# One product per tile with a 132-column matrix for the first graph-attention layer's rows and scores

### Which function is being tuned?

```python
def _gat_layer(x, src, dst, ea, W, We, a_src, a_dst, a_edge, b, n):
    h = x @ W
    e = ea @ We
    s = (h @ a_src)[src] + (h @ a_dst)[dst] + e @ a_edge
    s = jax.nn.leaky_relu(s, NEG_SLOPE_ATT)
    smax = jax.ops.segment_max(s, dst, num_segments=n)
    ex = jnp.exp(s - jax.lax.stop_gradient(smax)[dst])
    denom = jax.ops.segment_sum(ex, dst, num_segments=n)
    alpha = ex / denom[dst]
    out = jax.ops.segment_sum(h[src] * alpha[:, None], dst, num_segments=n)
    return out + b

def _forward(...):
    ...
    x0 = _gat_layer(x, src, dst, ea, Ws[0], Wes[0], a_srcs[0], a_dsts[0], a_edges[0], biases[0], n)
    h = x0
    for i in range(MID):
        c = _gat_layer(h, ...)
        beta = math.log(THETA / (i + 1) + 1.0)
        h = (1.0 - ALPHA) * c + ALPHA * x0
        h = (1.0 - beta) * h + beta * (h @ mid_ws[i])
        h = jax.nn.leaky_relu(h, 0.01)
    return _gat_layer(h, ..., n)
```

### What does the change do?

The rows of the first attention layer for a group are no longer made from x0t. They come from the same transposed activations (yt) that the layer itself multiplies, one slot earlier, by four products with a matrix of 132 columns, `cat_w`: the layer's weights (128 columns), the second layer's two scores worked out through those weights (2 columns, made once), and the first layer's own two score vectors (2 columns). VectorE takes the result out of PSUM: two additions of a bias row `cat_b` (one per PSUM bank, 128x260 each) and one copy of the first layer's scores (128x8). The four narrow score products, ScalarE's copy of their result and ScalarE's copy of the rows (128x520) are gone. Both matrices are made once, ahead of the dense chain.

```diff
@@ once, ahead of the dense chain: tensor @@
+                pe.transpose(bank[1][:, 2 * D:3 * D], gat_w[:, 0, :], ident[:, :])
                 pe.transpose(bank[1][:, D:2 * D], chain_m[:, :], ident[:, :]).then_inc(p2d.h, 1)
+                pe.wait_ge(d2p.h, d2p.at(1))
+                pe.matmul(bank[2][:, 0:2], wqt[:, :], gat_s[:, 1, :], start=True, stop=True)
+                pe.matmul(bank[3][:, 0:2], wq[:, :], gat_s[:, 1, :], start=True, stop=True).then_inc(p2d.h, 1)
@@ once, ahead of the dense chain: vector @@
+                dve.tensor_copy(cat_w[:, 0:D], gat_w[:, 0, :])
+                dve.tensor_copy(cat_w[:, W:W + 2], gat_s[:, 0, :])
+                dve.tensor_copy(cat_b[:, 0:D], gat_b[:, 0, :])
+                dve.tensor_copy(wq[:, :], bank[0][:, 0:D])
+                go(dve.tensor_copy(wqt[:, :], bank[1][:, 2 * D:3 * D]))
+                dve.sem_inc(d2p.h, 1)
+                dve.wait_ge(p2d.h, p2d.at(2))
+                dve.tensor_copy(cat_w[:, D:W], bank[2][:, 0:2])
+                dve.tensor_copy(cat_b[:, D:W], bank[3][:, 0:2])
@@ dense chain: tensor @@
-                    def scores_0(q):
-
+                    def rows_0(q):
+
+                        pe.wait_ge(d_ht[OUT].h, d_ht[OUT].at(q + 1))
                         if q >= 1:
+                            pe.wait_ge(d_row[0].h, d_row[0].at(q))
                             pe.wait_ge(d_scr.h, d_scr.at(q))
-                        if q >= 2:
-                            pe.wait_ge(d_row[0].h, d_row[0].at(q - 1))
                         if q >= 4:
                             pe.wait_ge(d_row[2].h, d_row[2].at(q - 3))
-                        for j in range(GT):
-                            mm = pe.matmul(pair[0][:, 2 * W + 2 * j:2 * W + 2 * j + 2], yt[2][:, q % 2, j * D:(j + 1) * D],
-                                           gat_s[:, 0, :], start=True, stop=True)
-                        mm.then_inc(d_sc.h, 1)
+                        for k in range(GT):
+                            at = k // 2 * GT * D + k % 2 * (W + 2)
+                            mm = pe.matmul(pair[0][:, at:at + W + 2], yt[2][:, q % 2, k * D:(k + 1) * D], cat_w[:, :],
+                                           start=True, stop=True)
+                        mm.then_inc(d_nm[0].h, 1)
...
                     def rows(q, l):
 
-                        if l == 0:
-                            pe.wait_ge(d_x0.h, d_x0.at(q + 1))
-                            pe.wait_ge(d_scr.h, d_scr.at(min(q + 2, NGD)))
-                            if q >= 3:
-                                pe.wait_ge(d_row[2].h, d_row[2].at(q - 2))
-                        else:
-                            pe.wait_ge(d_h[l].h, d_h[l].at(q + 1))
+                        pe.wait_ge(d_h[l].h, d_h[l].at(q + 1))
                         if l == 1 and q >= 3:
                             pe.wait_ge(d_row[3].h, d_row[3].at(q - 2))
-                        if l >= 2:
-                            pe.wait_ge(d_row[l - 2].h, d_row[l - 2].at(min(q + 3, NGD)))
+                        if l == 2:
+                            pe.wait_ge(d_row[0].h, d_row[0].at(min(q + 4, NGD)))
+                            pe.wait_ge(d_scr.h, d_scr.at(min(q + 4, NGD)))
+                        if l == 3:
+                            pe.wait_ge(d_row[1].h, d_row[1].at(min(q + 3, NGD)))
                         if q >= 1:
                             pe.wait_ge(d_row[l].h, d_row[l].at(q))
-                        a = x0t[:, q % X0R, :] if l == 0 else hl[l][:, q % 2, :]
+                        a = hl[l][:, q % 2, :]
...
                         if has(n - 7):
                             layer_0(n - 7)
-                            scores_0(n - 7)
+                            rows_0(n - 7)
                         if has(n - 1):
                             product(n - 1, MEAN)
-                        if has(n - 8):
-                            rows(n - 8, 0)
@@ dense chain: scalar @@
                             if k == OUT:
-                                act.wait_ge(d_sc.h, d_sc.at(q - 1))
+                                act.wait_ge(d_nm[0].h, d_nm[0].at(q - 1))
...
                             bias_0(n - 7)
-                            scores_0(n - 7)
-                        if has(n - 8):
-                            lift_rows(n - 8, 0)
@@ dense chain: vector @@
+                    def take_0(q):
+
+                        dve.wait_ge(d_nm[0].h, d_nm[0].at(q + 1))
+                        if q >= 3:
+                            dve.wait_ge(put_t[0][q % 3].h, put_t[0][q % 3].at(16 * (q // 3)))
+                        v = pair[0][:, :].rearrange("p (b c) -> p b c", b=2)[:, :, 0:2 * (W + 2)]
+                        v = v.rearrange("p b (j w) -> p b j w", w=W + 2)
+                        for b in range(2):
+                            ins = dve.tensor_tensor(rows_o[0][:, q % 3, 2 * b:2 * b + 2, :], v[:, b, :, 0:W], bc(cat_b[:, :], 2),
+                                                    ALU.add)
+                        ins.then_inc(d_row[0].h, 1)
+                        dve.tensor_copy(y2[:, q % 3, :, D:W].rearrange("p (b j) s -> p b j s", b=2), v[:, :, :, W:W + 2])\
+                           .then_inc(d_scr.h, 1)
...
                         if has(n - 1):
                             residual(n - 1, MEAN)
+                        if has(n - 7):
+                            take_0(n - 7)
                         if n >= 2:
                             invert(n - 1)
```

More of the change, by code:

```diff
@@ L167, in gnn @@
         back_m = sb("back_m", [P, P])
+        cat_w = sb("cat_w", [P, W + 2])
+        cat_b = sb("cat_b", [P, W])
         fixo = sb("fixo", [P, D])
@@ L518, in _ @@
                 pe.transpose(bank[1][:, 0:D], gat_b[:, 4, :], ident[:, :])
+                pe.transpose(bank[1][:, 2 * D:3 * D], gat_w[:, 0, :], ident[:, :])
                 pe.transpose(bank[1][:, D:2 * D], chain_m[:, :], ident[:, :]).then_inc(p2d.h, 1)
+                pe.wait_ge(d2p.h, d2p.at(1))
+                pe.matmul(bank[2][:, 0:2], wqt[:, :], gat_s[:, 1, :], start=True, stop=True)
+                pe.matmul(bank[3][:, 0:2], wq[:, :], gat_s[:, 1, :], start=True, stop=True).then_inc(p2d.h, 1)
             @block.vector
             def _(dve):
+                go = Chain(dve, dve_s)
                 for l in range(1, LAYERS):
@@ L533, in _ @@
                 dve.tensor_scalar(back_m[:, :], bank[1][:, D:2 * D], has_fix[:, 0:1], None, ALU.mult)
-        p2d.base += 1
+                dve.tensor_copy(cat_w[:, 0:D], gat_w[:, 0, :])
[7 more added lines that the diff above has]
+                dve.tensor_copy(cat_b[:, D:W], bank[3][:, 0:2])
+                dve_s.total = go.total
+        dve_s.base += dve_s.total
+        d2p.base += 1
+        p2d.base += 2
         x = t["x"]
@@ L1451, in dense_chain @@
             d_h = [None] + [sem(f"d_h{l}") for l in (1, 2, 3)]
-            d_max, d_sc, d_scr = sem("d_max"), sem("d_sc"), sem("d_scr")
+            d_max, d_scr = sem("d_max"), sem("d_scr")
             d_var, d_std, d_fac = sem("d_var"), sem("d_std"), sem("d_fac")
@@ L1692, in bias_0 @@
                            .then_inc(d_x0.h, 1)
[L1694 to L1698, removed]
                     def bias(q, l):
@@ L1867, in dense_chain @@
             each = [d_x0, *d_th, *d_ht, *d_res, *d_add, *d_mm, *d_nrm, *d_fm, *d_nm, *d_row, *d_w[1:], *d_h[1:], d_max,
-                    d_sc, d_scr]
+                    d_scr]
             for s in each:
```

### Where does the old version spend its time?

One profiled execution on the slowest core, in us unless ns is written; L12 is line 12 of the kernel. 1 busy time (PEld: TensorE's weight loads), 2 busy tenths in 40 slices (PEclk: granted clock), 3 DMA queues, 4 the chain that ended last, 5 costly groups with the idle time before them and its releaser, 6 DMA issues. The chain is left out here.

```text
span 14419.7 us, 187861 instructions
## 1 busy us (share of the span) xinstructions
PE 9249.4 (64%) x50850; PEld 7047.3 (49%) x50850; DVE 8937.1 (62%) x29335; ACT 6666.9 (46%) x15824; POOL 7108.4 (49%) x6482
## 2 busy tenths in 40 slices
PE   0566116666667779999999967746655465655840
PEld 0565116666665557777777755524433343333420
DVE  3788128877885556666666644435547687877940
ACT  0444015544545656666666644424435454444333
POOL 1777576646650012222222233347637676676757
PEclk9899558878779999999999988878778888888765
DMA  1555235545447863333333333323326565555642
GB/s 37 179 189 178 79 110 164 163 135 166 162 150 224 262 199 133 134 136 132 135 135 134 130 108 106 100 75 97 92 70 191 166 183 149 164 168 149 182 120 82
DMA packets 1073925, 2043.01 MB, mean 142 GB/s; under 512 B 179270, under 2 KB 338342, under 8 KB 1069182
## 3 DMA queue, kind: packets, MB, share of 16 engines
q1 hardware_dynamic: 897214, 1684.01, 35.1%
q0 software_dynamic: 175680, 347.00, 9.9%
HBM read 1063.76 MB, written 982.31 MB: 142 GB/s over the span
## 5 line engine op out<-in xcount | busy, mean ns | idle before, releaser
L2511 POOL DMA_INDIRECT grows<-gat_tab,new_i x1568 | 1701.7, 1085 | 827.8 <-issue 503.4
L1773 DVE SCALAR_TENSOR_TENSOR hl<-wt 128x512 f32<-128x512 f32 x588 | 524.7, 892 | 1143.8 <-ACT wt L1704 1143.8
L1526 POOL TENSOR_TENSOR res<-y,norm_rows 128x512 f32<-128x512 f32 x196 | 248.7, 1269 | 1996.9 <-ACT y L1728 1996.9
L2016 POOL DMA_INDIRECT grows<-tab_y,new_i x784 | 761.4, 971 | 863.2 <-DVEq L2310 470.0
L2611 PE MATMUL pair<-turn_w,h_b 128*128 128x130 f32 x3144 | 504.5, 309 | 651.5 <-DVE h_b L2790 579.7
L749 PE MATMUL bank<-sage_r,s_ht 128*128 128x128 f32 x4704 | 689.9, 293 | 298.6 <-DVE s_out L1020 133.8
L638 POOL TENSOR_TENSOR acc_p<-acc_p,s_out 128x512 f32<-128x512 f32 x392 | 592.6, 1512 | 524.1 <-DVE s_out L1024 518.5
L759 PE MATMUL bank<-ident,s_y 128*128 128x128 f32 x1179 | 269.6, 369 | 885.7 <-ACT s_y L846 884.2
L1728 ACT ACTIVATE y<-uo,mvs 128x128 f32<-128x128 f32 x1568 | 646.6, 485 | 409.1 <-DVE mvs L1827 409.1
L825 ACT ACTIVATE s_ht<-bank,bn_col 128x512 f32<-128x512 f32 x392 | 304.6, 777 | 1136.7 <-PE bank L741 1134.5
L1526 POOL TENSOR_TENSOR res<-yin,norm_rows 128x512 f32<-128x512 f32 x196 | 332.8, 1699 | 995.0 <-DMA yin<-tab_y 992.4
(11 more groups left out here) (485 smaller groups left out, 31405.8 us busy)
## 6 DMA issues: line engine op xcount, KB each, us to landing
gat_tab<-rows_o SPq DMA_DIRECT2D x776, 260.0 KB, 2.6
gat_tab<-eo SPq DMA_DIRECT2D x392, 260.0 KB, 2.8
spare<-gat_tab SPq DMA_DIRECT2D x392, 260.0 KB
sage_tab<-s_out SPq DMA_DIRECT2D x388, 256.0 KB
spare<-own_x SPq DMA_DIRECT2D x294, 256.0 KB, 2.7
zin<-sage_tab SPq DMA_DIRECT2D x146, 512.0 KB, 4.6
tab_y<-sk_yo SPq DMA_DIRECT2D x146, 512.0 KB, 7.3
tab_y<-y SPq DMA_DIRECT2D x194, 260.0 KB, 2.3
```

What stands on the lines that cost most here:

```text
L1526: pool.tensor_tensor(res[k][:, q % RES[k]], a, bc(b, GT), ALU.add).then_inc(d_res[k].h, 1)
L2016: pool.indirect_dma_start(out=arow[:, c % ring, :], out_offset=None, in_=src_tab[:, :], in_offset=bass.IndirectOffsetOnAxis(ap=new_i[:, c: ...
L2511: pool.indirect_dma_start(out=grows[:, c % ring, :], out_offset=None, in_=tab[:, :], in_offset=bass.IndirectOffsetOnAxis(ap=new_i[:, c:c + ...
```

### How long did it take before?

| what | value |
|---|---|
| time before, median of 3 (lowest to highest) | 14436.55 us (14432.24 to 14463.47) |
| the profiled execution's own time | 14421.56 us |
| its span in the profile | 14419.7 us |
| PE busy (TensorE matmul) | 9249.4 us, 64% |
| PEld busy (TensorE weight load) | 7047.3 us, 49% |
| DVE busy (VectorE) | 8937.1 us, 62% |
| ACT busy (ScalarE) | 6666.9 us, 46% |
| POOL busy (GpSimd) | 7108.4 us, 49% |

### Did it help?

The kernel now needs 2.8% less time.

| kernel | median | lowest to highest |
|---|---|---|
| before | 14444.53 us | 14432.24 to 14463.47 |
| changed | 14044.24 us | 14014.65 to 14056.28 |

The ratio is 0.9719 with a 95% interval of 0.9699 to 0.9738: 400 us less, where 260 us less was forecast. Both medians are of four executions. The profiled execution of the changed kernel took 14056.28 us, its span is 14054.5 us.

What follows compares the result with a forecast made beforehand. The ScalarE and VectorE loop, about 14.0 us a slot, was to become the limit: 2.2 us lost, 0.9 us gained, about 1.35 us with low clock, over some 192 slots 260 us; 14436 - 260 = 14176 us, range 14110 to 14270 us.

Steps and rivals of the forecast that it cites:

- What fills a slot: Dense chain, 15.31 us slot: TensorE's work, about 13 us after, and the ScalarE-VectorE loop, about 14.0 us, becoming the limit.
- What the loop loses: ScalarE-VectorE loop, per slot: ScalarE's waits and copies of 1.27, 0.59, 0.22 and 0.16 us go, together 2.2 us.
- What the loop gains: ScalarE-VectorE loop, per slot: VectorE's additions at 0.42 us each and copy at 0.17 us, about 0.9 us after overlap.
- The clock: Dense chain: net gain of 1.3 us a slot, about 1.35 us with low-clock stretches, which were kept.
- The way to the other side: Dense chain: VectorE's new work delays more than ScalarE wins, or TensorE's clock falls; slot 15.7 us, about 14510 us; chance 0.03.

### Why was the prediction right in its direction and too small in its size?

The change made the kernel 400 us faster (14444.53 to 14044.24 us, ratio 0.9719, interval 0.9699 to 0.9738). The main cause is a slot of the dense chain (one turn of the software pipeline, one for each group of 512 nodes) that is 1.49 us shorter at full clock, 15.31 to 13.82 us: over 196 groups 292 us. It is shorter because ScalarE no longer waits for the first layer's rows and copies them. The rest, about 106 us, is TensorE's clock: stretches of half clock, which had stretched some slots to 16.96 us, vanished. The chain itself shows the same two parts: it took 3153.6 us before, 3039.6 us in the kernel before with only its four 2-column products widened so that the clock stayed full, and 2743.4 us after the change, so 114 us and 296 us. The forecast was 14176 us, with a range of 14110 to 14270 us; the time lies below it.

**What fills a slot: right.** It was said that two things do, TensorE's nearly unbroken work and a loop in which ScalarE and VectorE hand work to each other, and that after the change the loop sets the slot and TensorE waits. In the changed kernel TensorE waits 0.85 us in each slot for VectorE; the other 12.97 us of the slot are the "about 13 us" that its own work was put at. The 132-column set took 1.06 us, though, and not what the four narrow products took, 0.95 us. Four more narrow products a slot on TensorE, 0.95 us, left the pace of the slots and the time alone (ratio to the kernel before 0.9724, against 0.9719 without them). Doing VectorE's two new additions twice lengthened the slot by 0.67 us and the kernel by about 131 us.

**What the loop loses: right.** ScalarE's wait of 1.27 us for the rows, their copy of 0.59 us, a wait of 0.22 us and the score copy of 0.16 us were put at 2.2 us together. They lay between two steps of VectorE, its addition to the variances (mvs, 128x12) and its leaky ReLU behind ScalarE's activation (hl<-wt). In the kernel before:

```profile
6900.97 0.17 DVE L1818 TENSOR_SCALAR mvs<-mvs 128x12 f32<-128x12 f32 x1
...
6905.31 0.69 DVE L1773 SCALAR_TENSOR_TENSOR hl<-wt 128x512 f32<-128x512 f32 x1 [3.56 <-ACT wt L1704]
```

These two start 4.34 us apart. In the changed kernel they start at 6646.69 and 6648.78 us, 2.09 us apart. That is 2.25 us less, and none of the four is left.

**What the loop gains: a size somewhat too large.** The new work on VectorE was estimated at 0.9 us after overlap. The single durations were close (421 ns for an addition of 260 elements, 157 ns for the copy of 8), but from the start of the additions to the start of the next instruction pass 6650.74 - 6649.99 = 0.75 us, since each starts before the one ahead of it has ended. So the net gain at full clock was 1.49 us instead of 1.3 us, 292 us over 196 groups instead of about 255. This alone would have left the time inside the range (14436 - 292 = 14144 us).

**The clock: the step that failed.** The prediction kept the stretches of low clock: it took 1.3 us at full clock and made 1.35 us a slot of it "with low-clock stretches", as if these would only shrink with the slot. They did not stay. The mean slot was 15.87 us and became 13.8 us. The price of the low clock stood in the rows before, as the mean slot less the slot at full clock: 15.87 - 15.31 = 0.56 us, over 196 groups 110 us, close to the 106 us measured. From 5500 to 7900 us the granted clock was 0.96 before, so part of the time was spent at 1.2 GHz instead of 2.4 GHz; after the change it is 1.00. Which part of the change did that was taken apart, with the four 2-column score products and TensorE's wait for x0t (the first layer's output) present or absent:

| kernel | four 2-column products | TensorE stands for x0t | granted clock, 5500 to 7900 us |
|---|---|---|---|
| before | yes | yes, 1.23 us | 0.96 |
| before, the four products widened to 128 columns | no | yes, 1.23 us | 1.00 |
| changed, the four products put back | yes | no | 1.00 |
| changed | no | no; 0.85 us for VectorE | 1.00 |
| changed, VectorE's two additions done twice | no | no; 1.39 us for VectorE | 1.00 |
| changed, with a wait for x0t put back | no | yes, 1.13 us, and 0.73 us for VectorE one set earlier | 0.97 |

So in the kernel before it took the narrow products, and by all that these runs show the wait as well: the narrow products, then one ordinary set, then the 1.23 us wait, and right behind it, in the slots at low clock, a set that took 1.93 us instead of 1.13 us. The wait's part rests on the changed kernel with the narrow products put back; the kernel before without its wait was not run. Widening the narrow products alone, with all waits as they were, made the kernel before 106 us faster (ratio 0.9925, interval 0.9908 to 0.9941). That is what the clock was worth, and 292 + 106 = 398 us is close to the measured gain of 400 us. The last row of the table adds that the clock can be low without any narrow product, there with two waits near each other. Why the clock was low in some slots and not in others with the same order of work stays open. The rows show only that the stretch of half clock moves against the slot: in four slots in a row of the kernel before (from 6756.03 us) the set right behind the wait took 1.93, 1.84, 1.75 and 1.66 us.

The Trainium skill bears on this: "TensorE: Matmul & The Clock Gate", section "A second HAM failure mode: psum-queue depth-cycling", tells of a kernel whose short idle times between groups of matmuls made the clock oscillate between its two levels. The traces agree in so far as the clock went down and up again here too with short idle times (clock 0.96 with the 1.23 us wait behind narrow products; the longest wait from 5500 to 7900 us was 1.5 us). The runs add that the same wait behind products of 128 columns left it at 1.00.

**The way to the other side: not met.** It was that VectorE's new work delays more than ScalarE wins, or that TensorE, packed closer, gets a lower clock. VectorE's 0.75 us stood against 2.25 us less on the way through ScalarE. The fullest TensorE of all runs, busy for 2387.95 of 2400 us with the narrow products put back, was granted the full clock. The time of 14510 us given for this case does not follow either: it sets a slot of 15.7 us against the 15.31 us at full clock, while the time before holds a mean slot of 15.87 us, against which 15.7 us would have been a little faster.

### What carries over to other kernels?

Before pricing a change on TensorE, look whether the granted clock of the stretch is below 1.00 and what stands just ahead of where it falls. If the change takes away one of the pieces there (a wait, products with very few columns), the low clock may go as a whole, and the gain from it is the mean slot less the slot at full clock, times the number of slots (110 us here), not scaled along.

Where two engines hand work back and forth, follow one turn through the timeline and price new work by start to start, not by the duration of one instruction; a wait on the busiest engine says little until it is seen who waits for whom.

### What did the runs show of the hardware that was not expected?

The records hold two matmuls for each of these products. With 2 moving columns one took 241 ns, with 128 columns 275 ns: with a new stationary operand each time, 126 columns more cost 34 ns, about 0.1 us for the set of four products (0.95 and 1.05 us). The wider ones did not lengthen the slot (15.32 against 15.31 us), and made the kernel before 0.75% faster through the clock. Here, doing arithmetic that nothing reads was cheaper than not doing it.

With a single wait of 1.39 us in each slot between ordinary products the clock stayed at 1.00; with waits of 0.73 and 1.13 us and one set of products between them it did not (0.97).
